# Six unit buffers and a written-out graph stage in a two-layer graph kernel

**Profile.** How to read it: one execution, slowest core, us unless ns; L and a number is a source line. 1 busy time by engine, 2 the same in 40 slices (tenths; PEclk the granted TensorE clock), 3 DMA queues, 4 the chain that set the end, 5 groups by cost and what they waited for, 6 DMA issues and landing times.

```text
span 765.0 us, 18839 instructions
## 1 busy us (share of the span) xinstructions
PE 705.8 (92%) x7164; PEld 616.5 (81%) x7164; DVE 574.1 (75%) x994; ACT 443.4 (58%) x572; POOL 168.4 (22%) x181
## 2 busy tenths in 40 slices
PE   8999999999999858999998999988999899999995
PEld 7878888888888747777777777777786799999994
DVE  4768888888888569999999999999986533443436
ACT  4734343343433479999999999999964411111122
POOL 1600000101000034444444444444420000000000
PEclk9999999999999979999999999999999999999999
DMA  6114534535342506777766777766729599999923
GB/s 202 75 41 180 188 144 150 179 110 200 129 161 113 193 0 264 287 297 296 290 274 274 281 290 292 288 274 274 284 108 419 220 427 424 427 424 430 426 95 111
DMA packets 30645, 182.47 MB, mean 239 GB/s; under 512 B 3600, under 2 KB 9104, under 8 KB 9104
## 3 DMA queue, kind: packets, MB, share of 16 engines
q1 hardware_dynamic: 30608, 181.95, 60.4%
HBM read 100.15 MB, written 81.79 MB: 238 GB/s over the span
## 4 chain that ended last, share of the span: by engine, by line
PE 40%; issue 33%; DVE 14%; POOL 9%; DVEq 2%; ACT 1%; DMA 1%; POOLq 0%; SPq 0%
PE banks L872 11%; PE banks L845 8%; POOL eb L489 8%; DVE att L1307 7%; PE banks L958 7%; PE banks L854 3%; PE bank L845 3%; DVE eb L1299 2%; PE banks L1025 1%; PE banks L971 1%; PE banks L886 1%; DMA wqkv<-in_wkT 1%; PE banks L827 1%; DVE hmax L1299 1%; PE banks L831 1%
## 5 line engine op out<-in xcount | busy, mean ns | idle before, releaser
L1299 DVE CUSTOM_DVE_ANT_0 eb<-eb,adjt 128x2048 f32<-128x2048 f32 x64 | 146.7, 2292 | 20.8 <-POOL eb L489 20.2
L489 POOL TENSOR_SCALAR eb<-eb 128x2048 f32<-128x2048 f32 x64 | 121.8, 1904 | 162.7 <-DVE hmax L1299 156.5
L636 ACT ACTIVATE eb<-eb,hneg 128x2048 f32<-128x2048 f32 x64 | 128.3, 2004 | 7.8 <-POOL hneg L493 3.7
L632 ACT ACTIVATE eb<-f2b,fnat 128x2048 f32<-128x2048 f32 x64 | 127.1, 1989 | 0.0
L958 PE MATMUL banks<-ident,eb 128*128 128x128 f32 x768 | 100.0, 281 | 28.2 <-DVE att L1307 26.5
L971 PE MATMUL banks<-att,xw 128*64 128x128 f32 x2048 | 125.7, 276 | 0.0
L958 PEld LDWEIGHTS banks<-ident,eb 128*128 128x128 f32 x768 | 84.9, 143 | 43.0 <-DVE att L1307 43.0
L971 PEld LDWEIGHTS banks<-att,xw 128*64 128x64 f32 x2048 | 110.5, 137 | 10.6 <-issue 10.6
L1307 DVE COPY att<-banks 128x1536 f32<-128x1536 f32 x64 | 112.2, 1753 | 2.7 <-PE banks L958 2.7
L872 PE MATMUL banks<-vhl,att_hl 128*128 128x512 f32 (+1 forms) x512 | 103.0, 348 | 0.0
L578 ACT ACTIVATE att_hl<-banks 128x512 fp32r<-128x512 f32 x64 | 38.4, 600 | 102.3 <-PE banks L854 101.0
(11 more groups left out here) (160 smaller groups left out, 916.0 us busy)
## 6 DMA issues: line engine op xcount, KB each, us to landing
att_dram<-att SPq DMA_DIRECT2D x60, 1024.0 KB, 4.3
ring<-att_dram SPq DMA_DIRECT2D x30, 2048.0 KB, 18.8
adjt<-in_adj SPq DMA_DIRECT2D x16, 1024.0 KB, 6.7
adjm_dram<-msk SPq DMA_DIRECT2D x16, 1024.0 KB, 4.8
adjt<-adjm_dram SPq DMA_DIRECT2D x16, 1024.0 KB, 6.4
x_sb<-in_x SPq DMA_DIRECT2D x4, 512.0 KB, 6.8
out<-ob SPq DMA_DIRECT2D x8, 256.0 KB, 2.5
wqkv<-in_wqT SPq DMA_DIRECT2D x1, 256.0 KB, 3.9
```

Of the source, the lines that this page charges most:

```text
L489: pool.tensor_scalar(eb[:, h], eb[:, h], ABOVE_ONE, 0.5, ALU.add, ALU.mult).then_inc(sig_ready, 1)
L632: act.activation(eb[:, h], f2b[:, h], ACT.Tanh, bias=f1).then_inc(tanh_ready, 1)
L636: act.activation(eb[:, h], eb[:, h], ACT.Exp, bias=hneg[:, b, h:h + 1], accum_out=hsum[:, b, h:h + 1]).then_inc(exp_ready, 1)
L1299: dve.tensor_tensor_reduce(eb[:, h], eb[:, h], adjt[:, b], 1.0, -3.0e38, ALU.mult, ALU.max, hmax[:, b, h:h + 1]).then_inc(hmax_ready, 1)
```

**Old kernel.**

| what | value |
|---|---|
| time, median of 3 runs | 767.06 us (765.72 to 767.93) |
| the profiled execution's own time, and its span | 766.8 us, 765.0 us |
| busy: TensorE, VectorE, ScalarE, GpSimd | 705.8, 574.1, 443.4, 168.4 us |
| maximum with the adjacency (L1299, VectorE) | 64 of 2292 ns |
| copy of a transposed unit (L1307, VectorE) | 64 of 1753 ns |
| sigmoid (L489, GpSimd) | 64 of 1904 ns, 156.5 us idle before it behind the maximum |
| exponential (L636) and tanh (L632, ScalarE) | 64 of 2004 ns, 64 of 1989 ns |
| products with the ring (L1053, TensorE) | 1920 of 274 ns, pipelined, 55.7 us busy for each half |
| memory traffic in the last four of 40 slices of 19.1 us | 426, 430, 95, 111 GB/s |

**Computes.**

```python
h = relu(layernorm(x))                        # layer 0
q, k, v = h @ Wq.T + bq, h @ Wk.T + bk, h @ Wv.T + bv
x = x + softmax(q @ k.T / sqrt(D) + 2 * adj) @ v

X = relu(layernorm(x))                        # layer 1
Xw = X_head @ W[head]                         # per head
f1, f2 = Xw @ V[head, 0], Xw @ V[head, 1]
att = masked_softmax(adj * sigmoid(f1[:, None] + f2[None, :]), adj != 0)
Xn = batchnorm(att @ Xw)                      # over the nodes
emb = batchnorm(elu(Xn @ enc_W.T + b) + Xn)
Y = elu((att @ emb_head) @ W[head].T)         # per head, same att
x = x + batchnorm(elu(Y @ dec_W.T + b) + Y)
```

**Patch.** The units move through six buffers (`slot`), and a sigmoid waits for the maximum of two units before it. The loops of the graph stage over the tiles are written out on all engines but the DMA queue's. The last tile of the first stage is written out too: f2 of the first three quarters of the columns is spread between its products, and tanh, sigmoid and maximum of the first unit are done for these columns ahead of the rest. The row's rstd is no longer multiplied into the rows but into their product with the head weights, as the scale of ScalarE's copy. The encoder's batch norm is done for each of the two feature chunks by itself, the first under the last products of the second, and the MLP takes its six first half products ahead. The head weights of the last stage are scaled by the second batch norm and multiplied into the embedding once (`project_emb`, in place of transposes), so that the last stage has no product with them per tile. The core of the diff:

Buffers, and which parts of the column broadcast come early:

```diff
         eb = at("eb", [P, H, N], 64)
+        eb_more = at("eb_more", [P, 2, N], 160)
+        SLOTS = H + 2
+        def slot(m, h):
+            n = (H * m + h) % SLOTS
+            return eb[:, n] if n < H else eb_more[:, n - H]
...
-        F2_PARTS = [(h, g) for h in range(2) for g in range(LAST)] + [(2, 0), (2, 1)]
+        F2_PARTS = [(h, g) for h in range(3) for g in range(LAST)]
         F2_EARLY = len(F2_PARTS)
-        F2_PARTS += [(0, LAST), (1, LAST), (2, 2), (2, LAST)] + [(3, g) for g in range(NCH)]
-        F2_ACT = list(range(F2_EARLY - 1)) + [F2_EARLY]
+        F2_PARTS += [(0, LAST), (1, LAST), (2, LAST)] + [(3, g) for g in range(NCH)]
+        F2_ACT = list(range(F2_EARLY + 1))
+        EARLY, LATE = slice(0, LAST * CH), slice(LAST * CH, N)
         F2_DVE = [n for n in range(H * NCH) if n not in F2_ACT]
```

GpSimd:

```diff
+            def sigmoid(i, m, h, after):
                 wait_apart(pool, tanh_ready, H * i + h + 1)
                 if after:
-                    wait_apart(pool, hmax_ready, H * i + h)
-                pool.tensor_scalar(eb[:, h], eb[:, h], ABOVE_ONE, 0.5, ALU.add, ALU.mult).then_inc(sig_ready, 1)
...
+                    wait_apart(pool, hmax_ready, H * i + h - 1)
+                pool.tensor_scalar(slot(m, h), slot(m, h), ABOVE_ONE, 0.5, ALU.add, ALU.mult).then_inc(sig_ready, 1)
...
-            def tile_d(i, b, first=False):
+            def tile_d(i, m, last=False):
                 for h in range(H):
-                    sigmoid(i, h, not (first and h == 0))
-                    if h > 0:
-                        negate_max(i, b, h - 1)
-                    elif not first:
-                        negate_max(i - 1, 1 - b, H - 1)
-            tile_d(0, 0, first=True)
-            with pool.Fori(1, T - 1, 2) as i:
-                tile_d(i, 1)
-                tile_d(i + 1, 0)
-            tile_d(T - 1, 1)
-            negate_max(T - 1, 1, H - 1)
...
+                    if h < 2:
+                        sigmoid(i, m, h + 2, True)
+                    elif not last:
+                        sigmoid(i + 1, m + 1, h - 2, True)
+                    negate_max(i, m, h)
+            sigmoid_part(LATE, tanh_ready, sig_ready)
+            negate_max(0, 0, 0)
...
+            for h in range(2, H):
+                sigmoid(1, 1, h - 2, True)
+                negate_max(0, 0, h)
+            for i in range(1, T - 1):
+                tile_d(i, i)
+            tile_d(T - 1, T - 1, last=True)
```

ScalarE:

```diff
-                               both[:, :, 0:P], ACT.Copy).then_inc(xw_copied, 1)
+                               both[:, :, 0:P], ACT.Copy, scale=rstd).then_inc(xw_copied, 1)
...
-            for n in F2_ACT[:6]:
+            def tanh_part(part, done):
+                act.activation(slot(0, 0)[:, part], f2b[:, 0, part], ACT.Tanh, bias=fnat[:, 0, 0:1]).then_inc(done, 1)
+            for g in range(3):
+                head(T - 1, g)
+            relu_hnT(T - 2)
+            for n in range(LAST):
+                copy_f2(n)
+            act.wait_ge(f2_act, LAST)
+            tanh_part(EARLY, tanh_early)
+            head(T - 1, 3)
+            copy_xw(T - 2, 0)
+            for n in range(LAST, F2_EARLY - 1):
                 copy_f2(n)
             relu_hnT(T - 1)
-            copy_f2(F2_ACT[6])
-            copy_xw(T - 1)
-            copy_f2(F2_ACT[7])
...
+            tanh_part(LATE, tanh_ready)
...
+                wait(act, eT_filled, 2 * (H * i + h - SLOTS + 1))
...
-                act.activation(eb[:, h], f2b[:, h], ACT.Tanh, bias=f1).then_inc(tanh_ready, 1)
...
+                act.activation(slot(m, h), f2b[:, h], ACT.Tanh, bias=f1).then_inc(tanh_ready, 1)
...
-                    if h < 2 and first:
-                        tanh_first(h + 2)
-                    elif h < 2:
-                        tanh(i, h + 2)
+                    if h == 0 and first:
+                        exp(i, m, h)
+                        tanh_first(3)
...
+                    if h == 0:
+                        tanh(i, m, 3)
...
-                        tanh(i + 1, h - 2)
+                        tanh(i + 1, m + 1, h - 1)
...
-            tanh_first(1)
...
+            def affine_enc(c, g, done):
+                cs = slice(g * CH, (g + 1) * CH)
+                act.activation(xc[:, c, cs], xc[:, c, cs], ACT.Identity, bias=bnb[:, c:c + 1], scale=bna[:, c:c + 1]
+                               ).then_inc(done, 1)
+            act.wait_ge(enc_b, 1)
+            for g in range(NCH):
+                affine_enc(0, g, xn0_ready)
...
-                if n >= 4:
-                    copy_emb(n - 4)
-            for n in range(4, T // 2):
-                copy_emb(n)
+            act.wait_ge(bn_a, 1)
+            for c in range(KC):
+                act.activation(w_scaled[:, c], wTbd[:, c], ACT.Copy, scale=bna[:, c:c + 1]).then_inc(w_scaled_ready, 1)
...
-                act.wait_ge(yw_done, n + 1)
-                act.activation(e1, bank[2][:, 0:D].rearrange("p (c n) -> p c n", c=KC), ACT.Exp
-                               ).then_inc(e1_ready, 1)
+                act.wait_ge(yt_ready, KC * (n + 1))
+                act.activation(e1, yt, ACT.Exp).then_inc(e1_ready, 1)
```

TensorE:

```diff
+            transpose_probs(T - 1, 1, 0)
+            transpose_probs(T - 1, 1, 1)
+            attend(T - 1, 0)
+            transpose_probs(T - 1, 1, 2)
+            transpose_hn(T - 2)
             pe.wait_ge(scores_used, NCH * T)
             pe.wait_ge(xw_copied, 2 * TPC * (NCH - 1))
-            for n in range(6):
+            for n in range(LAST):
+                spread_f2(n)
+            attend(T - 1, 1)
+            transpose_probs(T - 1, 1, 3)
+            project_w(T - 2)
+            attend(T - 1, 2)
+            attend(T - 1, 3)
+            for n in range(LAST, F2_EARLY - 1):
                 spread_f2(n)
             transpose_hn(T - 1)
-            spread_f2(6)
+            spread_f2(F2_EARLY - 1)
             project_w(T - 1)
-            spread_f2(7)
...
-            tile_d(2, 0)
-            with pe.Fori(3, T - 1, 2) as i:
-                tile_d(i, 1)
...
+            for i in range(2, T - 1):
+                tile_d(i, i)
...
+            pe.wait_ge(xc_ready, T - 1)
+            spread_rinv(T - 1, 0)
             attend_pair(T - 1, 1, 1, 0)
             attend_pair(T - 1, 1, 1, 1)
-            spread_rinv(T - 1, 1)
-            keep_warm(40, bank[0])
...
+            pe.wait_ge(attA, H * T)
+            pe.wait_ge(attB, H * T)
...
+            def mlp_enc(n, a):
+                g, f = n // KC, n % KC
+                if a == 0:
+                    pe.wait_ge(xn0_ready, g + 1)
+                    wait(pe, z_relu, n - 5)
+                elif g < XN1_DVE:
+                    pe.wait_ge(xn1_dve, g + 1)
+                else:
+                    pe.wait_ge(xn1_act, g - XN1_DVE + 1)
+                last = pe.matmul(bank[n % 6][:], wmlp[:, 0, a, f * P:(f + 1) * P],
+                                 xc[:, a, g * CH:(g + 1) * CH], start=(a == 0), stop=(a == KC - 1))
+                if a == KC - 1:
+                    last.then_inc(z_done, 1)
...
+            for n in range(6):
+                mlp_enc(n, 0)
+            for n in range(KC * NCH):
+                if n >= 6:
+                    mlp_enc(n, 0)
+                mlp_enc(n, 1)
...
+            def project_emb(n):
...
+                wait(pe, emb_ready, n - 3)
...
-                        last = pe.transpose(bank[4 + n % 4][:, t * D + a * P:t * D + (a + 1) * P],
-                                            hb[:, a, j * P:(j + 1) * P], ident[:])
-                last.then_inc(embT_filled, 1)
...
+                        last = pe.matmul(bank[4 + n % 4][:, t * D + a * P:t * D + (a + 1) * P],
+                                         hb[:, a, j * P:(j + 1) * P], w_scaled[:, a])
...
+                last.then_inc(emb_filled, 1)
+            def spread_emb_bias():
+                pe.wait_ge(bn_b, 1)
+                pe.wait_ge(z_relu, KC * NCH)
+                for a in range(KC):
+                    last = pe.matmul(bank[0][:, a * P:(a + 1) * P], bnb[:, a:a + 1].broadcast_to([P, P]), wTbd[:, a])
+                last.then_inc(emb_bias_done, 1)
+            pe.wait_ge(hb_ready, KC * NCH)
+            pe.wait_ge(w_scaled_ready, KC)
+            project_emb(0)
+            spread_emb_bias()
+            for n in range(1, T // 2):
+                project_emb(n)
...
                 wait(pe, yt_ready, KC * (n - 1) + c + 1)
+                if isinstance(n, int) and n == c == 0:
...
+                    if isinstance(n, int) and n == c == 0 and j % 2 == 0:
+                        pe.wait_ge(emb_ready, j // 2 + 1)
...
-            def times_w(n):
-                pe.wait_ge(yt_ready, KC * (n + 1))
-                wait(pe, yc_ready, n)
-                for c in range(KC):
-                    last = pe.matmul(bank[2][:, c * P:(c + 1) * P], wTbd[:, c], yt[:, c])
...
                 attend_emb(n, ring[b][0], 0)
-                times_w(n - 1)
+                mlp(n - 1)
```

(198 more changed lines are left out.)

149 lines of the change are left out of this document (77 added, 72 removed).

**Predicted.** The prediction took ScalarE to set the pace in the graph stage, where the change acts most, and TensorE to be busy throughout the last stage. Its terms, -10 - 5 + 11 - 11 - 1 = -16 us, gave 751 us, range 739 to 761.

**Outcome.** Run time went down by 2.5%.

The changed kernel takes 747.59 us (median of 4 runs, 747.0 to 748.5), beside 766.39 us for the kernel before on the same chip: ratio 0.9753, 95% interval 0.9733 to 0.9773. Its profiled execution took 747.0 us, with a span of 745.2 us.

A forecast was written before the change was run, and what follows sets the result against it.

The forecast's parts named there:

- Graph stage: Graph stage: early sigmoid through six buffers and written-out code cut 4.57 us a unit to 4.41 over 62 units, -10 us.
- Entry: Before the first exponential: only a quarter of tanh, sigmoid and maximum remains, but two more tanh come first; -5 us.
- Encoder: Encoder: the early first feature chunk saves nothing, since VectorE's three passes of 0.7 us a block set the pace.
- Later start of the last stage: Before the last stage: TensorE waits for statistics, rstd and scaled weights, then projects, 7 us; slow after idling, 4 more: +11.
- Last stage: Last stage: TensorE is busy throughout and the 64 products with the head weights, 11.3 us, leave it; -11 us.
- End: Kernel's end: its chain shortens by 1 us; the loads, done by about 730 us, should not bind.
- The strongest case for a slower kernel: Graph stage: memory sharing stretches the maximum 0.7 us a unit, giving about 5 us a unit, 785 us; slower 0.06.
- the step ahead of it: Graph stage, premise of the slower case: GpSimd's sigmoid now overlaps VectorE's two-input maximum.

**Why the prediction was right.**

The forecast was 751 us in a range of 739 to 761, faster; measured were 747.59 us. Term by term, all in us, from the two profiles:

- **Graph stage, forecast -10 by a pace of 4.41 instead of 4.57 us a unit: -9.5.** The new pace is ScalarE's own, as forecast: in steady work its exponential, tanh and copy follow each other without a gap (starts 440.49, 442.48, 444.38 and, for the next exponential, 444.85), 4.36 us a unit. That the mean came out at 4.41 is partly luck: three late ones among the first seven exponentials cost 4.2 us that the forecast did not have, and the last units are 1.7 us faster than the pace. This stage is the main cause of the measured gain, as the last stage's larger gain is mostly spent again at its start. Before, a ring of two engines set the pace: VectorE's maximum released GpSimd's sigmoid, and that sigmoid released the next maximum, 4.59 us a turn in loops, with a larger gap at both hand-overs, against 4.42 when written out. The forecast put the gain on the sigmoid, running a unit further ahead through six buffers, and on the written-out code together; the runs show two cures for one ring, of which either is nearly enough. With the loops put back alone the kernel took 752.6 us, with the old sigmoid order alone 748.4, with both back 759.6, and then the stretch from the second to the 64th exponential was 282.4 us long, as before the change (282.6), not 273.1. The kernel before, with its loops written out and nothing else, took 760.5 us instead of 765.45, and 274.8 us for that stretch. Their gains do not add.
- **Entry, forecast -5: -5.3 at the second exponential.** The first starts 7.2 us earlier, and the additional tanh before the second takes 1.9 of it. No run took the early columns alone out, so this term rests on the two traces.
- **Encoder, forecast 0, as VectorE's three passes of 0.7 us a block were to set the pace before and after: -1.5.** VectorE sets it now, but at 1.80 us a block. Before, TensorE did: 1.72 us a block for its products in the first half, 2.16 in the second with 0.44 for the transposes between them. The first block itself comes only 0.4 us earlier behind the 64th exponential. It is not the missing transposes that bring the 1.5: with the head weights put back into the last stage, and so with these transposes, the stretch was as short (32.87 us beside 32.86). Whether the products taken ahead or the separate chunks do, no run tells.
- **Later start of the last stage, forecast +11 (7 of waiting and projecting, 4 of a slow TensorE): +10.6.** The size was right by luck, as the errors of its parts cancel. TensorE waits 2.5 us behind the statistics and then projects for 9.3; of this sum, 11.75 us, the kernel before had spent 1.2. The forecast gave the projection itself some 4 us. But at a granted clock of 1.00 TensorE was busy for 5.00 of 5.00 us (591.5 to 596.5) and got through a product in about 0.11 us (47 are recorded there), so the 64 products and 4 for the bias take about 7.4 (an estimate). TensorE sets the end of the stretch: VectorE, which adds the bias to them, was busy for 4.41 of the 5.00. The remaining 1.9 us or so are the slow clock, less than the 4 that were forecast: the first 8 products took 2.04 us at a granted clock of 0.50.
- **Last stage, forecast -11: -14.0.** This is the term that was mis-sized most. The 64 products with the head weights were counted (11.3 us), but not the tail of the stage. Behind the last product with the ring, TensorE waited for VectorE's ELU of the last tile, 2.72 us before and 1.81 now, and then ran the last 8 decoder products in 2.07 us at a granted clock of 0.50 before and in 1.16 at 1.00 now: 1.8 us in all. One half of the products with the ring took 54.9 us instead of 55.7, which makes up the rest. Put back, the head weights made the kernel 752.1 us, 4.5 above the changed kernel, which is at the edge of the noise; about 2.9 of it is a TensorE at half clock in that kernel's first product. So the fold goes with 14 us less in the last stage and nets only some 1.6 (4.5 - 2.9) to 3.4 (14.0 - 10.6).
- **End, forecast -1: 0.0** behind the last rstd, 11.2 us in both profiles; the tail ahead of it got 1.8 us shorter, which is counted in the last stage. The 32 transposes of the output took 5.35 us instead of 4.12, at a granted clock of 0.50 from 738 to 741 us; the kernel before was granted 1.00 in its own.

The strongest case for a slower kernel, that the sigmoid beside VectorE's two-input maximum would stretch it by 0.7 us a unit, did not come, because the step ahead of it failed: in steady work the sigmoid hardly runs beside the maximum. It starts as one maximum ends and is over about when the next starts (440.44 to 442.34, next maximum at 442.29), so the maximum's mean between 320 and 540 us rose only from 2292 ns to 2307 and 2313 ns. Where they overlapped longest, at the entry, the maximum took 3.97 us. What falls into the maxima instead is GpSimd's negated maximum (below), which has slack in steady work; at the start the third exponential waited 2.37 us for one.

**What to carry to other kernels.**

When two engines release each other in a ring, add up one turn from the timeline, with the gaps; if it is longer than the busiest engine's work for a unit, a shorter gap or a looser order anywhere in the ring moves the pace until that engine sets it, and a second cure then buys nothing. What a loop adds between instructions cost time here where it lay in that ring: 0.17 us a unit, 8 us over 48 units in the trace and 5.0 in the medians; with the sigmoid ahead, looped units kept ScalarE's pace but for the loop's turn. Work folded out of a repeated stage into its start is worth the difference, so time the work at the start, and what waits for it, before counting the products saved.

**What the runs showed of the hardware that had not been expected.**

**GpSimd and a two-input VectorE pass hold each other up.** The timeline of the changed kernel in steady work:

```profile
442.29 2.28 DVE L1414 CUSTOM_DVE_ANT_0 eb<-eb,adjt 128x2048 f32<-128x2048 f32 x1
442.31 2.33 POOL L524 TENSOR_SCALAR hneg<-hmax 128x1 f32<-128x1 f32 x1
...
446.60 0.21 POOL L524 TENSOR_SCALAR hneg<-hmax 128x1 f32<-128x1 f32 x1
446.84 2.01 ACT L687 ACTIVATE eb<-f2b,fnat 128x2048 f32<-128x2048 f32 x1
446.98 2.27 DVE L1414 CUSTOM_DVE_ANT_0 eb_more<-eb_more,adjt 128x2048 f32<-128x2048 f32 x1
```

The same operation on one number to a partition takes 0.21 us when no maximum runs and 2.33 us when one has started 0.02 us earlier; it ends within 0.1 us of that maximum. In the kernel before, where it was over before the next maximum started, it took 210 ns on average. In the other order it is VectorE that is held up: the maximum that started at 277.70 us, beside a sigmoid that ended at 279.53, took 3.97 us instead of 2.28. The Trainium skill, "SBUF — State Buffer", section "Who interferes with whom", says that a VectorE instruction with two inputs in SBUF holds the second read port, which GpSimd shares, and that whichever issues second blocks; this trace agrees in both orders (2.33 against 0.21 us, 3.97 against 2.28).

**A loop's turn cost a wait.** In the changed kernel with its graph stage in rounds of six tiles, TensorE stood idle for 2.65 us at the turn, with nothing in the profile that it waited for, and two exponentials came 1.3 and 1.1 us late, the second of them behind a negated maximum held up as above. With the old sigmoid order as well TensorE stood idle for 2.77 us, and two exponentials came 2.4 and 0.8 us late. The loops of two tiles in the kernel before show no such step in the 4.58 us pace. The Trainium skill, "Runtime: NRT & Kernel Launch", section "Instruction fetch mechanics", says that a taken branch to code outside a small window must fetch it before going on; the 2.65 us would fit, and no run here tells it from another cause.

**The clock after an idle TensorE.** Behind 10.29 us without a product the changed kernel's TensorE was granted 0.50 (1.2 GHz) until 590.5 us, and 1.00 (2.4 GHz) from 591.5 on; the stretches of its profile (us, busy and count of TensorE, its weight loads, VectorE, ScalarE and GpSimd, granted clock, memory share, GB/s):

```profile
587.50:590.50 3.00, 2.92 (x14) 2.94 (x15) 0.00 (x0) 0.00 (x0) 0.00 (x0) 0.50 1.02 434
590.50:591.50 1.00, 1.00 (x9) 1.00 (x9) 0.88 (x3) 0.00 (x0) 0.00 (x0) 0.85 0.95 401
591.50:596.50 5.00, 5.00 (x47) 5.00 (x46) 4.41 (x13) 0.00 (x0) 0.00 (x0) 1.00 0.94 395
```

So the slow clock cost the start of the last stage about 1.9 us (the estimate above), as TensorE sets the pace of that stretch. At the last tile the kernel before was granted 0.50 from 748 to 751 us, behind 2.72 us without a product; the changed kernel, behind 1.81 us, was granted 1.00 there.
